# Chunk projections: q and k as three products of rounded parts, expert weights formed ahead of the split

## The diff under test

The columns of q and k in the weights get parts once, at the start of the stage. The products of q and k then go through `three_passes` on these parts and on the parts of the tokens, which were made for the experts already. On VectorE, six of the eight small operations that form the experts' coefficients move from behind the split of q and k to ahead of it; the two that need the places in the queue stay behind it.

```diff
         split = Split(c, q_out, k_out)
+        qk_parts = TwoParts(c, "w_qk", [P, DT, 2 * D])
         we_parts = TwoParts(c, "we", [P, DT, NE1, D])
         xn_parts = TwoParts(c, "xn_t", [P, DT, T])
...
                                         ps[:, 6 + j].rearrange("p (i h e) -> p i h e", i=2, h=NH)).then_inc(v_copied, 1)
-                    for n in range(split.TILES):
-                        split.dve(dve, b, n)
                     dve.wait_ge(w2_ready, b + 1)
                     link(dve.tensor_scalar(w1[:, :], w2[:, :], 1.0, None, ALU.add))
                     link(dve.reciprocal(w1[:, :], w1[:, :]))
                     link(dve.tensor_tensor(w2[:, :], w2[:, :], w1[:, :], ALU.mult))
+                    dve.tensor_tensor(t1[:, :, :], sel1[:, :, :], wide(w1), ALU.mult).then_inc(coef_step, 1)
+                    dve.tensor_tensor(t2[:, :, :], sel2[:, :, :], wide(w2), ALU.mult).then_inc(coef_step, 1)
+                    dve.wait_ge(coef_step, b * 3 + 2)
+                    link(dve.tensor_tensor(t1[:, :, :], t1[:, :, :], t2[:, :, :], ALU.add))
+                    for n in range(split.TILES):
+                        split.dve(dve, b, n)
                     dve.wait_ge(queue_done, b + 1)
                     dve.tensor_scalar(keep[:, :, :], ps[:, 1, 0:TT * NE1].rearrange("p (i e) -> p i e", e=NE1), float(CAP1),
                                       None, ALU.is_lt).then_inc(coef_step, 1)
-                    dve.tensor_tensor(t1[:, :, :], sel1[:, :, :], wide(w1), ALU.mult).then_inc(coef_step, 1)
-                    dve.tensor_tensor(t2[:, :, :], sel2[:, :, :], wide(w2), ALU.mult).then_inc(coef_step, 1)
                     dve.wait_ge(coef_step, b * 3 + 3)
-                    link(dve.tensor_tensor(t1[:, :, :], t1[:, :, :], t2[:, :, :], ALU.add))
                     dve.tensor_tensor(coef[:, :, :], t1[:, :, :], keep[:, :, :], ALU.mult).then_inc(coef_ready, 1)
...
                 norm(0)
                 all_made(dve)
+                for m in range(DT):
+                    qk_parts.take_high(dve, w_qkv[:, m, 0:2 * D], (slice(None), m))
+                for m in range(DT):
+                    qk_parts.take_low(dve, w_qkv[:, m, 0:2 * D], (slice(None), m), m + 1)
...
                     pe.wait_ge(moe_sum, b * SUMS + 1)
+                    pe.wait_ge(qk_parts.ready, DT)
+                    pe.wait_ge(xn_parts.ready, b * DT + DT)
                     for n in range(split.TILES):
                         for m in range(DT):
-                            last = pe.matmul(ps[:, 2 + n], w_qkv[:, m, n * P:(n + 1) * P], xn_t[:, m], start=(m == 0),
-                                             stop=(m == DT - 1))
+                            last = three_passes(pe, ps[:, 2 + n], qk_parts.both((slice(None), m, slice(n * P, (n + 1) * P))),
+                                                xn_parts.both((slice(None), m)), m == 0, m == DT - 1)
                         last.then_inc(qk_done, 1)
...
                     pe.wait_ge(we_parts.ready, DT)
-                    pe.wait_ge(xn_parts.ready, b * DT + DT)
                     experts(range(12))
```

## The program it belongs to

```python
def _mha_residual(x, Wq, Wk, Wv, Wo, num_heads):
    q = (x @ Wq).reshape(*lead, S, num_heads, hd)
    k = (x @ Wk).reshape(*lead, S, num_heads, hd)
    v = (x @ Wv).reshape(*lead, S, num_heads, hd)
    ...
chunks = _mha_residual(chunks, Wq_l, Wk_l, Wv_l, Wo_l, NUM_HEADS)

def _L1_ffn_ref(x, Wr, We):
    logits = jnp.einsum('btd,ed->bte', x, Wr)
    top_vals, top_idx = jax.lax.top_k(logits, K)
    w = jax.nn.softmax(top_vals, axis=-1)
    ...
    pos_all = jnp.cumsum(oh, axis=1) - oh
    keep = pos < C
    ...
    expert_out = jnp.einsum('becd,edf->becf', expert_in, We)
    ...
    out = jnp.einsum('btk,btkd->btd', w, gathered)
```

## Baseline

| what | value |
|---|---|
| time, median of 3 runs | 4029.27 us (4028.17 to 4030.89) |
| profiled execution, its own time | 4033.94 us |
| profiled execution, span | 4032.2 us |
| busy share PE / PEld / DVE / ACT / POOL | 83% / 43% / 79% / 57% / 41% |
| mean granted TensorE clock | 0.904 |
| stretch 1278 to 1316 us, eight batches' stage: PE busy, DVE busy | 36.48 us, 33.57 us of 38.00 us |

### One profiled run, no edit

The page is one execution under the profiler, slowest core; times in us unless marked ns, Lnnn a source line. Parts: engine busy times, 40 slices in busy tenths (PEclk is TensorE's granted clock), DMA queues, the critical chain, the costliest instruction groups (busy, mean ns, idle before and its releaser), DMA issues. The chain is left out here.

```text
span 4032.2 us, 57054 instructions
## 1 busy us (share of the span) xinstructions
PE 3348.7 (83%) x16610; PEld 1749.8 (43%) x16610; DVE 3173.7 (79%) x5119; ACT 2281.8 (57%) x2721; POOL 1648.9 (41%) x775
## 2 busy tenths in 40 slices
PE   6857888989979997848799999799985997777776
PEld 3422333333337775625333333599984551112111
DVE  6868999999978887826589886477775667888887
ACT  4755666666652326714266666222212657999998
POOL 0008998989971110022100000000014336889996
PEclk9878999999989998968799999899997997788888
DMA  3443333333213346827622332211113462434442
GB/s 108 167 162 148 137 136 137 137 137 137 101 53 110 109 136 171 197 80 247 203 59 75 73 78 55 78 44 51 42 53 108 139 182 76 122 116 121 123 120 89
DMA packets 294390, 465.44 MB, mean 115 GB/s; under 512 B 40711, under 2 KB 237960, under 8 KB 273790
## 3 DMA queue, kind: packets, MB, share of 16 engines
q1 hardware_dynamic: 249838, 412.98, 32.2%
q10 hardware_dynamic: 44432, 51.10, 4.7%
HBM read 322.44 MB, written 141.33 MB: 115 GB/s over the span
## 5 line engine op out<-in xcount | busy, mean ns | idle before, releaser
L1072 PE MATMUL mamba_psum<-mamba_hc,mamba_ident 128*128 128x512 f32 x1024 | 545.9, 642 | 90.1 <-DVE mamba_hc L975 73.3
L914 POOL TENSOR_TENSOR mamba_drive<-mamba_u,mamba_b_all 128x1024 f32<-128x1024 f32 x256 | 597.6, 2351 | 21.4 <-DMA mamba_b_all<-bc 21.4
L3411 POOL TENSOR_TENSOR distance_dist<-distance_dist,distance_least_all 128x2048 f32<-128x2048 f32 x124 | 559.0, 4541 | 78.5 <-DMA distance_least_all<-distance_least_rows 78.5
L962 ACT ACTIVATE mamba_psum<-mamba_dt,mamba_a_neg 128x512 f32<-128x512 f32 x512 | 334.5, 683 | 290.6 <-DVE mamba_hc L975 283.5
L997 DVE TENSOR_TENSOR_SCAN mamba_psum<-mamba_psum,mamba_drive 128x512 f32<-128x512 f32 x352 | 414.8, 1216 | 44.0 <-POOL mamba_drive L914 29.2
L2886 POOL TENSOR_TENSOR scatter_out<-scatter_out,scatter_s 128x512 f32<-128x512 f32 x16 | 28.0, 1756 | 1030.4 <-ACT scatter_out L2902 1016.1
L2476 DVE TENSOR_REDUCE causal_row_max<-causal_psum 128x1 f32<-128x512 f32 x512 | 333.2, 683 | 75.9 <-PE causal_psum L2546 66.3
L1072 PEld LDWEIGHTS mamba_psum<-mamba_hc,mamba_ident 128*128 128x128 f32 x1024 | 175.1, 194 | 415.1 <-DVE mamba_hc L975 241.4
L2435 ACT ACTIVATE causal_probs<-causal_psum 128x1024 f32<-128x1024 f32 x256 | 250.8, 1021 | 123.9 <-PE causal_psum L2569 123.7
L3587 PE MATMUL distance_psum<-distance_shared_k_stacks,distance_shared_q_stacks 102*128 102x512 bf16 x512 | 208.8, 504 | 113.6 <-DVE distance_least L3505 57.3
L3505 DVE TENSOR_REDUCE distance_least<-distance_psum 128x2 f32<-128x1024 f32 x256 | 294.5, 1215 | 9.2 <-PE distance_psum L3587 8.6
(11 more groups left out here) (455 smaller groups left out, 7958.0 us busy)
## 6 DMA issues: line engine op xcount, KB each, us to landing
mamba_b_all<-bc SPq DMA_DIRECT2D x32, 1024.0 KB, 4.8
mamba_c_all<-bc SPq DMA_DIRECT2D x32, 1024.0 KB, 6.7
distance_least_all<-distance_least_rows SPq DMA_DIRECT2D x32, 1024.0 KB, 4.7
choice_w<-L_ffn_w SPq DMA_DIRECT2D x16, 1024.0 KB, 5.2
z<-mamba_in_z SPq DMA_DIRECT2D x8, 1024.0 KB
xc<-mamba_in_xc SPq DMA_DIRECT2D x8, 1024.0 KB, 3.9
dt<-mamba_in_dt SPq DMA_DIRECT2D x8, 1024.0 KB, 4.0
u<-mamba_in_u SPq DMA_DIRECT2D x8, 1024.0 KB, 4.3
```

Source lines behind the costliest of these rows:

```text
L914: pool.tensor_tensor(drive[:, n % DRIVES:n % DRIVES + 2], u[:, slot, m].unsqueeze(1).broadcast_to([P, 2, T]), b_all[:, s:s + 2], ALU.mult) ...
L962: act.activation(ps[:, DECAY_BANK + n % RING], dt[:, slot, m], ACT.Exp, scale=a_neg[:, m, s:s + 1]).then_inc(decay_ready, 1)
L1072: pe.matmul(ps[:, Y_BANK + m % 2], ident[:, :], hc[:, n % PRODUCTS], start=False, stop=(s == DS - 1)).then_inc(y_summed, 1)
L3411: pool.tensor_tensor(dist[:, g % 2, kt], dist[:, g % 2, kt], least_all[:, g % 2], ALU.subtract).then_inc(shifted, 1)
```

## Timing with the edit

Run time went down by 0.63%.

The kernel became faster: 4002.28 us (4001.28 to 4007.17, 4 runs) beside 4028.72 us (4025.2 to 4030.89, 4 runs) of the kernel before. The ratio is 0.9937, with a 95% interval from 0.9924 to 0.9949; the medians lie 26.4 us apart.

The account below looks back on a forecast made before the run. TensorE was taken to bound the stage, busy 36.48 of 38.00 us. Shorter products and the removed wait, 1.4 us each, made 2.8 us a batch, 22.4 us in eight, less 1 us: 4007 us, between 4001 and 4015.

Parts of the forecast that it names:

- the shorter products of q and k: TensorE, q and k products: 24 matmuls at 0.23 us, about 5.5 us instead of 6.86, 1.4 us less a batch.
- the wait of 1.4 us: TensorE at the second group of tokens: wait for VectorE, 1.4 us a batch, 11.4 us in eight, goes.
- the first product of the experts to be added up about 4.1 us earlier: VectorE, last batch: first product added up near 1487.5 us instead of 1491.60, before TensorE ends four units near 1489.7.
- the last piece of the split and the two operations left behind it: VectorE beside GpSimd: these may be held up in place of the six moved operations; no size given.
- The feared outcome: VectorE's split held up by GpSimd at every operation, first product 4 us later, about 4050 us; slower by over 0.2%: 0.03.
- took off 1 us for the first batch: Start of the stage: VectorE forms the weights' new parts in about 2 us, so 1 us less gain.
- The sum of the prediction: Whole stage: shorter q and k plus the removed wait, 2.8 us a batch, 22.4 us in eight.

## Afterwards

### Why the prediction was right

The change made the kernel 26.4 us faster by the medians (4028.72 to 4002.28 us; 4007 us was forecast), and the main causes are two that add up: q and k take TensorE 1.4 us less in each batch, and TensorE's wait for VectorE at the second group of tokens is gone, which gives 1.9 us more. A batch took 37.78 us before and takes 34.47 us now. With the three passes alone it took 36.38 us, with the new order of VectorE's operations alone 35.85 us; the two gains, 1.40 and 1.93 us, make 3.33 us, beside 3.31 us measured together.

- The prediction priced the shorter products of q and k at 1.4 us a batch, from the pace of 0.23 us of the experts' passes. Measured from the router's matmuls to those of the queue, TensorE went from 12.10 us (1472.58 to 1484.68) to 10.73 us (1447.80 to 1458.53), 1.37 us less. From their own first matmul on, q and k went only from 6.86 to 5.68 us, 1.18 us less, where about 5.5 us was reckoned; the other 0.19 us is that this first matmul starts 5.05 us behind the router's in place of 5.24, and why it does stays open. Shortening TensorE's work shortened the batch by as much, because TensorE set the pace and VectorE's chain moved ahead along with it: with the three passes alone the first product was added up 17.65 us behind the router's first matmul in place of 19.02 us, and the wait stayed at 11.3 us in eight batches.
- It said that the wait of 1.4 us comes from tiny operations of VectorE standing beside GpSimd, and goes when they run before GpSimd starts. The run that kept the old products and the old order, and only let GpSimd start behind the coefficients, shows the cause: the operations on 128x4 elements took 0.16 us in place of 1.14 and 0.87 us, and the batch 35.84 us, as with the new order. With the three passes and GpSimd held back likewise, the old order reached 4001.96 us, the time of the changed kernel.
- It expected the first product of the experts to be added up about 4.1 us earlier, with the last piece of the split and the two operations left behind it perhaps held up by GpSimd instead. Counted from the start of q and k, it came 3.89 us earlier (13.78 us before, 9.89 us now), and the last subtraction of the split did grow, from 0.69 to 1.66 us; of the two operations the multiplication took 0.94 us, the comparison 0.18 us. The feared outcome, a split that is held up at every operation, needed GpSimd to start earlier than it does: by this kernel's order ScalarE first copies all four tiles out and rounds the first remainder, so that in the last batch GpSimd began at 1459.91 us, when the third subtraction had ended (1459.60 us).
- It took off 1 us for the first batch, where the parts of the weights are formed. From the router's first matmul to the second group of tokens that batch went from 24.24 us (1203.98 to 1228.22) to 21.98 us (1201.34 to 1223.32), 2.3 us less, against 2.95 us in the last batch (20.08 to 17.13 us): 0.7 us was lost there. Forming the parts took VectorE 2.04 us (1198.96 to 1201.00), as reckoned. In this batch alone a wait of 0.21 us for VectorE stayed, and the split's last cast beside GpSimd took 1.39 us in place of 0.42.

The term that was mis-sized is the wait. It was taken as the 1.4 us that the list of waits gives, and the batch gave back 1.93 us with the order alone. The starts of matmuls before the change account for it in three pieces. First, the gap between the starts of the matmuls on either side of the wait was 1.81 us where 0.23 us is the pace, so 1.58 us were lost:

```profile
1490.85 0.39 PE L388 MATMUL chunks_in_psum<-chunks_in_we_high,chunks_in_xn_t_low 128*128 128x512 f32 x1
1492.66 0.50 PE L388 MATMUL chunks_in_psum<-chunks_in_we_high,chunks_in_xn_t_high 128*128 128x512 f32 x1 [1.42 <-DVE chunks_in_moe L1385]
```

Secondly, the next matmul behind the wait came after 0.33 us in place of 0.23 (1454.88 to 1455.21 in the last batch but one), 0.10 us more. Thirdly, VectorE, being late, ran without idle time from its first product to the next batch's norm (after the change it waits there for TensorE twice, 0.30 and 0.36 us), so that the turning of that batch and the unit behind it waited too: from the last matmul of unit 11 to the first of unit 12 it took 1.34 us (1465.66 to 1467.00) before and takes 1.11 us (1441.11 to 1442.22) now, 0.23 us less. Together these are 1.91 us. The waits of the weight loads tell it at a glance; before the change they name the sums of products 15 times, once in each of eight batches and once more in each of the seven that turn a next one:

```profile
PEld chunks_in_psum L388 <- DVE chunks_in_moe L1385: 16.8, 15, 1.9
```

After the change two short ones are left:

```profile
PEld chunks_in_psum L388 <- DVE chunks_in_moe L1387: 0.9, 2, 0.6
```

The sum of the prediction, 2.8 us a batch, was therefore 0.5 us a batch too small, and that is most of what lies between 4007 us and the 4002.28 us measured. Over the stage, 25.2 us were gained (304.9 to 279.7 us from the router's first to the experts' last matmul).

### What to carry to other kernels

When tiny operations on VectorE show five times their usual duration, look at what GpSimd does in the same microseconds before counting the operations: moving them ahead of it, or holding GpSimd back until they are done, gave the same 1.9 us a batch here. Price a wait from the starts of the work on either side of it, and look for the later waits that the same lateness causes. Shorter work on the engine that sets the pace, and a wait of that engine taken away, add up.

### What the runs showed of the hardware

- Beside GpSimd's subtractions, which read two SBUF operands, VectorE's operations with two SBUF operands took 0.87 to 1.20 us in place of 0.16 to 0.19 us, and the addition of a constant to 128x4 elements within SBUF 1.14 in place of 0.16 us. The reciprocal took 0.18 us in both cases, and the comparison that reads PSUM 0.19 us. The Trainium skill, SBUF — State Buffer, section "Who interferes with whom", says that a VectorE instruction with two SBUF inputs contends with a GpSimd instruction that reads SBUF, and that one with at most one SBUF input, outside VectorE's two-port modes, does not. The traces agree on the first with the operations on two operands, and on the second with the reciprocal and the comparison. The addition of a constant has one SBUF input and was held up all the same; whether it ran in a two-port mode no run here shows.
- GpSimd's time differed as well: its four subtractions took 5.00 us beside VectorE's small operations and 4.54 us when they stood beside VectorE's sums of products out of PSUM. Those sums did not notice GpSimd: seven of them took 3.81 us with it (from 1474.17 us, GpSimd held back) and 3.81 us without it (from 1492.12 us, kernel before).
